# The output projection and the last mixed layer, moved into the loop over the heads of the second attention

## What was changed

The output projection, the last mixed layer and the stores become jobs of the plan, chunk by chunk: as soon as the four units of a chunk are finished, its 512 attended rows are transposed (`turn_out`), projected in two halves (`project`), normalized (`norm`), transposed again (`turn_xn`) and mixed in two halves (`mix`), through the same ring of two PSUM slots. For the first three chunks ScalarE takes the results out of PSUM and scales the normalized rows, and GpSimd adds them to x; for the last chunk VectorE does both. The inverse root is now worked out on VectorE from a first guess and three steps. The preferences of the plan are changed, and that of a score now depends on how much work ScalarE has queued.

```diff
+MIX_SCALE = 0.5 / float(np.sqrt(RANK))
...
+def inverse_root(nc, link, out, value, scratch):
+    bits = mybir.dt.int32
+    link(nc.vector.tensor_scalar(scratch.bitcast(bits), value.bitcast(bits), 1, None, ALU.arith_shift_right))
+    link(nc.vector.tensor_scalar(out.bitcast(bits), scratch.bitcast(bits), -1.0, ROOT_GUESS, ALU.mult, ALU.add))
+    for _ in range(3):
+        link(nc.vector.tensor_tensor(scratch, out, out, ALU.mult))
+        link(nc.vector.tensor_tensor(scratch, scratch, value, ALU.mult))
+        link(nc.vector.tensor_scalar(scratch, scratch, -0.5, 1.5, ALU.mult, ALU.add))
+        link(nc.vector.tensor_tensor(out, out, scratch, ALU.mult))
...
-PREFER = {"turn": -0.3, "finish": -0.3, "scores": -0.05, "maxima": 0.0, "values": 0.1}
+PREFER = {"turn": -0.2, "finish": -0.2, "scores": 0.0, "maxima": 0.0, "values": 0.05, "output": 0.0}
+SCORES_PER_LAG, LAG_LIMIT = 0.1, 1.7
+OUTPUT = (("turn_out", 0), ("project", 0), ("project", 1), ("turn_xn", 0), ("mix", 0), ("mix", 1))
+RING = ("maxima", "turn", "finish", "turn_out", "project", "turn_xn", "mix")
+ROOT_GUESS = float(0x5f3759df)
...
+def helped(n):
+    return n // NG < NCH - 1
...
-    while scored < GROUP * len(steps) or valued < len(steps) or len(finished) < units:
+    while outputs < len(OUTPUT) * NCH:
         choices = []
         free = slot_free[jobs % 2]
         for n in sorted(shift_at):
@@ -1389,13 +1406,22 @@
         for n in sorted(finish_at):
             if n not in finished:
                 choices.append((wide_start(max(free, finish_at[n]), "whole"), PREFER["finish"], "finish", n))
+        m = outputs // len(OUTPUT)
+        if m in output_at:
+            choices.append((wide_start(max(free, output_at[m][1]), "whole"), PREFER["output"], "output", NG * m + NG - 1))
+        for n, ready in norm_at.items():
+            choices.append((max(ready, vector_at - 0.5), 0.0, "norm", n))
+        for n, ready in scale_at.items():
+            choices.append((max(ready, scalar_at - 0.5), 0.0, "scale", n))
...
+                at = narrow_start(max(bank_free[scored % 3], ready_at[n]), (h % 2,))
+                queued = min(max(scalar_at - at - RESULT * 2, -LAG_LIMIT), LAG_LIMIT)
+                choices.append((at, PREFER["scores"] + SCORES_PER_LAG * queued, "scores", n))
...
+        if kind == "norm":
+            vector_at = max(vector_at, norm_at.pop(n))
+            out.append((vector_at, "vector", ("norm", n)))
+            vector_at += 5.0 if helped(n) else 6.5
+            if helped(n):
+                scale_at[n] = vector_at + SIGNAL
+            else:
+                output_at[n // NG] = (3, vector_at + SIGNAL)
+                out.append((vector_at + SIGNAL, "pool", ("bias", n)))
+            continue
+        if kind == "scale":
+            scalar_at = max(scalar_at, scale_at.pop(n))
+            out.append((scalar_at, "scalar", ("scale", n)))
+            scalar_at += 1.8
+            output_at[n // NG] = (3, scalar_at + SIGNAL)
+            pool_at = max(pool_at, scalar_at + SIGNAL)
+            out.append((pool_at, "pool", ("bias", n)))
+            pool_at += 2.7
+            continue
...
+        elif kind == "output":
+            m = n // NG
+            k = output_at.pop(m)[0]
+            what, part = OUTPUT[k]
+            turns = what in ("turn_out", "turn_xn")
+            end = ready = at + (1.0 if turns else 1.75)
+            half_free = [end, end]
+            out.append((at, "tensor", (what, n, jobs, part)))
+            if turns or helped(n):
+                scalar_at = max(scalar_at, end + RESULT)
+                out.append((scalar_at, "scalar", (what, n, jobs, part)))
+                scalar_at += 1.0 if turns else 0.55
+                slot_free[jobs % 2] = taken = scalar_at + SIGNAL
+                if turns:
+                    ready = taken
...
+            if all(i in finished for i in range(n // NG * NG, n // NG * NG + NG)):
+                output_at[n // NG] = (0, vector_at + SIGNAL)
...
-        attention_heads(core, scratch, first_query, key, v_one, attended)
-        attention_output(core, attended, w_o_t)
+        attention_heads(core, scratch, first_query, key, v_one, attended, w_o_t, out)
...
+                for event in plan["pool"]:
+                    kind, n, *a = event
+                    if kind == "bias":
+                        pool.wait_ge(s["xn_ready"], n // NG + 1)
+                        tiles = x[:, tiles_of(n), :]
+                        nc.gpsimd.tensor_tensor(tiles, tiles, core.half_bias[:].unsqueeze(1).broadcast_to([P, TPC, DIM]), ALU.add).then_inc(s["biased"], 1)
+                        continue
+                    if kind in ("project", "mix"):
+                        part, = a
+                        wait_slot(pool, part_place[kind, n, part])
+                        if kind == "mix":
+                            pool.wait_ge(s["biased"], n // NG + 1)
+                        tiles = x[:, tiles_of(n, part), :]
+                        nc.gpsimd.tensor_tensor(tiles, tiles, moved(kind, part), ALU.add).then_inc(s["added"], 1)
+                        continue
+                    kt, step = a
...
+                for n in range(NG - 1, len(UNITS), NG):
+                    if helped(n):
+                        sp.wait_ge(s["added"], added_by_pool["mix", n, 1])
+                    else:
+                        sp.wait_ge(s["slot_taken"], reads[place["mix", n]])
+                    sp.dma_start(rows_out[:, tiles_of(n), :], x[:, tiles_of(n), :]).then_inc(s["stored"], 16)
...
+                    elif kind in ("turn_out", "turn_xn"):
+                        r = a[0]
+                        if kind == "turn_out":
+                            pe.wait_ge(s["slot_taken"], finished_chunk(n))
+                        else:
+                            pe.wait_ge(s["xn_ready"], n // NG + 1)
+                        for k in range(ND):
+                            for i in range(TPC):
+                                of = attended[:, TPC * j + i] if kind == "turn_out" else xn[:, i]
+                                last = nc.tensor.transpose(slot[r % 2][:, k, i * P:(i + 1) * P], of[:, k * P:(k + 1) * P], core.ident)
+                        last.then_inc(s["filled"], 1)
+                    elif kind in ("project", "mix"):
+                        r, part = a
+                        turned, weights = (attended_t, w_o_t) if kind == "project" else (xn_t, core.mixed)
+                        wait_slot(pe, place["turn_out" if kind == "project" else "turn_xn", n])
+                        for i in range(2):
+                            for k in range(ND):
+                                last = nc.tensor.matmul(slot[r % 2][:, 0, i * DIM:(i + 1) * DIM],
+                                                        turned[:, k, (2 * part + i) * P:(2 * part + i + 1) * P],
+                                                        weights[:, k, :], start=(k == 0), stop=(k == ND - 1))
+                        last.then_inc(s["filled"], 1)
...
+                    elif kind == "project":
+                        r, part = a
+                        dve.wait_ge(s["filled"], r + 1)
+                        tiles = x[:, tiles_of(n, part), :]
+                        nc.vector.tensor_tensor(tiles, slot[r % 2][:, 0, :].rearrange("p (t d) -> p t d", d=DIM), tiles, ALU.add)\
+                          .then_inc(s["slot_taken"], 1)
+                    elif kind == "norm":
+                        if helped(n):
+                            dve.wait_ge(s["added"], added_by_pool["project", n, 1])
+                        else:
+                            dve.wait_ge(s["slot_taken"], reads[place["project", n]])
+                        for i in range(TPC):
+                            last = nc.vector.bn_stats(stats[:, i, :], x[:, TPC * j + i, :])
+                        link(last)
+                        for i in range(TPC):
+                            last = nc.vector.bn_aggr(moments[:, i, :], stats[:, i, :])
+                        link(last)
+                        link(nc.vector.tensor_scalar(var[:], moments[:, :, 1], LN_EPS, None, ALU.add))
+                        inverse_root(nc, link, rstd[:], var[:], scratch_var[:])
+                        if helped(n):
+                            nc.vector.scalar_tensor_tensor(offset[:], moments[:, :, 0], -1.0, rstd[:], ALU.mult, ALU.mult).then_inc(s["offset_ready"], 1)
+                            continue
+                        dve.wait_ge(s["filled"], place["turn_xn", n - NG] + 1)
+                        for i in range(TPC):
+                            last = nc.vector.tensor_scalar(xn[:, i, :], x[:, TPC * j + i, :], moments[:, i, 0:1], rstd[:, i:i + 1],
+                                                           ALU.subtract, ALU.mult)
+                        last.then_inc(s["xn_ready"], 1)
+                    elif kind == "mix":
+                        r, part = a
+                        dve.wait_ge(s["filled"], r + 1)
```

(74 more changed lines are left out.)

34 lines of the change are left out of this document (19 added, 15 removed).

## The computation

```python
def _L1_attn_ref(x, Wq, Wk, Wv, Wo):       # 16 heads of width 16, causal, S = 2048, E = 256
    ...
    scores = jnp.einsum('bhsd,bhtd->bhst', q, k) * attn_scale
    scores = jnp.where(causal, -jnp.inf, scores)
    probs = jax.nn.softmax(scores, axis=-1)
    out = jnp.einsum('bhst,bhtd->bhsd', probs, v)
    out = out.transpose(0, 2, 1, 3).reshape(B, S, E)
    return out @ Wo.T

def _L1_ffn_ref(x, factors, bias):         # rank 8
    mixed = jnp.einsum('btd,rde->bte', x, factors)
    return mixed / math.sqrt(rank) + bias
...
x = x + _L1_attn_ref(_layernorm(x, axis=-1), L1_attn_Wq, L1_attn_Wk, L1_attn_Wv, L1_attn_Wo)
x = x + 0.5 * _L1_ffn_ref(_layernorm(x, axis=-1), L1_ffn_factors, L1_ffn_bias)
```

## The kernel as it stood

| what | value |
|---|---|
| median of three runs | 1953.37 us (1953.34 to 1963.35) |
| the profiled execution | 1954.15 us, its span 1952.4 us |
| TensorE (PE) busy over the span | 1731.2 us, 89% |
| VectorE (DVE) busy | 1529.0 us, 78% |
| ScalarE (ACT) busy | 1179.7 us, 60% |
| GpSimd (POOL) busy | 983.2 us, 50% |

### Profiler output for the unedited kernel

How to read it: one execution, slowest core, us unless ns; L and a number is a source line. 1 busy time by engine, 2 the same in 40 slices (tenths; PEclk the granted TensorE clock), 3 DMA queues, 4 the chain that set the end, 5 groups by cost and what they waited for, 6 DMA issues and landing times. The chain is left out here.

```text
span 1952.4 us, 27188 instructions
## 1 busy us (share of the span) xinstructions
PE 1731.2 (89%) x9368; PEld 1005.0 (51%) x9368; DVE 1529.0 (78%) x2236; ACT 1179.7 (60%) x2043; POOL 983.2 (50%) x820
## 2 busy tenths in 40 slices
PE   4667899999999999999999997557978999999996
PEld 3544555555555565565555653456644444444445
DVE  6763888998898888988889887776658888887716
ACT  1145787776876777777778774111323577777760
POOL 0004798897896988979879886011401000010110
PEclk8786999999999999999999999677968899999988
DMA  3200000000000000000000000111430200200001
GB/s 100 63 16 24 1 1 1 15 1 15 1 1 15 1 6 10 1 15 1 0 7 1 1 1 3 45 46 38 97 55 2 33 2 2 34 2 2 2 2 43
DMA packets 26697, 34.34 MB, mean 18 GB/s; under 512 B 5312, under 2 KB 19648, under 8 KB 26432
## 3 DMA queue, kind: packets, MB, share of 16 engines
q1 hardware_dynamic: 25360, 31.28, 6.7%
q10 hardware_dynamic: 1200, 1.31, 0.2%
HBM read 26.03 MB, written 6.29 MB: 17 GB/s over the span
## 5 line engine op out<-in xcount | busy, mean ns | idle before, releaser
L1208 POOL TENSOR_TENSOR lath_summed<-lath_summed,lath_held 128x512 f32<-128x512 f32 x392 | 524.8, 1339 | 54.4 <-ACT lath_held L1114 27.5
L1922 ACT ACTIVATE atth_probs<-atth_score 128x512 f32<-128x512 f32 (+3 forms) x640 | 293.3, 542 | 156.4 <-PE atth_score L1841 154.1
L1279 DVE TENSOR_TENSOR lath_held<-lath_held,lath_shift 128x1024 f32<-128x1024 f32 (+2 forms) x352 | 331.2, 968 | 24.6 <-PE lath_shift L1027 15.0
L1108 ACT ACTIVATE lath_held<-lath_score 128x1024 f32<-128x1024 f32 (+2 forms) x352 | 283.7, 828 | 105.1 <-DVE lath_largest L1232 51.5
L1881 DVE TENSOR_REDUCE atth_maxima<-atth_slot 128x2 f32<-128x1024 f32 (+3 forms) x288 | 285.9, 1041 | 53.5 <-PE atth_slot L1824 52.5
L1114 ACT ACTIVATE lath_held<-lath_held 128x1024 f32<-128x1024 f32 (+2 forms) x352 | 292.6, 861 | 48.7 <-DVE lath_held L1279 47.1
L1014 PE MATMUL lath_out<-lath_held,lat_latent 128*64 128x512 f32 (+1 forms) x1152 | 302.9, 591 | 8.0 <-ACT lath_held L1114 4.3
L998 PE MATMUL lath_score<-lath_query_hi,lat_key_hi 128*128 128x512 f32 x576 | 246.7, 428 | 22.8 <-ACT lath_held L1108 17.7
L1769 POOL TENSOR_SCALAR_AFFINE_SELECT atth_probs<-atth_probs 128x512 f32<-128x512 f32 x64 | 40.6, 635 | 433.9 <-ACT atth_probs L1922 433.9
L1003 PE MATMUL lath_score<-lath_query_hi,lat_key_lo 128*128 128x512 f32 x576 | 231.0, 401 | 0.0
L1232 DVE TENSOR_TENSOR lath_largest<-lath_score,lath_largest 128x1024 f32<-128x1024 f32 (+2 forms) x240 | 211.5, 881 | 17.6 <-PE lath_score L1003 12.6
(11 more groups left out here) (345 smaller groups left out, 2920.6 us busy)
## 6 DMA issues: line engine op xcount, KB each, us to landing
att_first_query<-att_scratch SPq DMA_DIRECT2D x12, 256.0 KB, 9.1
atth_query<-att_scratch SPq DMA_DIRECT2D x12, 256.0 KB, 8.9
ffn_a_w<-in_L_ffn_W SPq DMA_DIRECT2D x2, 1024.0 KB
lat_raw_out<-in_L_attn_w_out SPq DMA_DIRECT2D x8, 256.0 KB, 2.7
lat_rope<-in_c_rope_feature SPq DMA_DIRECT2D x1, 2048.0 KB, 10.8
ffn_b_w<-in_L_ffn_W SPq DMA_DIRECT2D x2, 1024.0 KB, 7.1
mix_a_factors<-in_L_ffn_factors SPq DMA_DIRECT2D x8, 256.0 KB, 4.3
att_scratch<-attp_high SPq DMA_DIRECT2D x4, 512.0 KB, 2.8
```

Source lines behind the costliest of these rows:

```text
L1108: nc.scalar.activation(part_columns(slot(n), tiles, q0), part_columns(score_bank[n % 2], tiles, q0), ACT.Copy)\
L1208: nc.gpsimd.tensor_tensor(total, total, slot(n)[:, i, :], ALU.add).then_inc(s["tiles_summed"], 1)
L1279: nc.vector.tensor_tensor(columns, columns, added, ALU.subtract)\
L1922: nc.scalar.activation(probs[:, step % PROB_STEPS, h, q0:CH], score_bank[u % 3][:, q0:CH], ACT.Exp, scale=SCALE1)\
```

## Measured

About level: a run takes 0.45% less time than it did.

| kernel | median | executions | ratio to the kernel before |
|---|---|---|---|
| before | 1961.57 us | 20, 1951.46 to 1972.61 | |
| after | 1950.83 us | 20, 1948.59 to 1954.85 | 0.9955 (0.9942 to 0.9968) |

The change makes the kernel faster by 0.45% by the ratio (0.32 to 0.58%), 8.8 us of 1961.57; the two medians lie 10.7 us apart. The profile of the kernel before, span 1952.4 us, is of an execution of 1954.15 us, nearly the shortest, while most of its executions took some 10 us more, so differences between profiles and between medians are given apart.

The account below looks back on a forecast made before the run. The prediction took TensorE to bound the middle of the heads, with a serial tail after the last unit. Heads 18 us longer less 31 us of tail made 13 us faster: 1940 us, range 1922 to 1960 us.

Parts of the forecast that it names:

- That the middle of the heads is bound by TensorE: Middle of the heads: TensorE bounds the kernel, drawn busy for 99.48 of 100 us, VectorE for 83.89, ScalarE for 72.59.
- Heads longer by 18 us (30 for the work, 12 saved): Heads: 30 us longer for three chunks' moved TensorE work, less 12 us for filled gaps and the new order.
- 10 us of TensorE for each chunk: Output work: projection 14.0 us, mixing 14.0, two transpose sets 5.91 each, 40 us in all, 10 us a chunk.
- Tail shorter by 31 us (56 to 25): Behind the last unit: only one chunk's serial work is left, 25 us in place of 56.
- 5 us to the last store and a lower clock together: End of the tail: an estimated 5 us for the last store and a lower clock, within the 25 us.
- Faster by 13 us, 1953 to 1940: Whole kernel: 18 us longer heads less 31 us of tail, 13 us faster; over 0.5% faster had chance 0.58.
- The way to the other side, output jobs that make others wait: Two-slot ring in the heads: 18 output jobs each cost 1 us more, ranking fills nothing; heads grow 48 us, time 1970 us.

## Afterwards

### Why the gain came, and why it is not the one that was forecast

**The main cause.** The change does two things at once, and they pull apart. The new order of the heads (new preferences, and scores ranked by ScalarE's queue), put alone into the kernel before, took it from 1963.2 to 1937.9 us; which of the two parts brings it was not separated. Planning the output projection and the last mixed layer into the heads, with the old preferences, took it from 1963.3 to 1970.8 us, and on top of the ranking from 1937.9 to 1950.8 us. The measured gain of 0.45% is what 25 us of new order leave after 13 us of loss by the moved work. Of the 25 us some 15 stand between the traces (spans of 1952.4 and 1937.1 us) and between the shortest executions (1951.5 and 1936.6). The other 10 us come from the kernel before, which took some 10 us more at a lower granted clock in most of its executions; with the new order one of four did, too few to say how often. The loss by the moved work is 12 to 13 us by either measure with the new order, and 12.4 us between the shortest executions with the old one. (With the ranking, below, means the kernel before with this new order alone.)

**That the middle of the heads is bound by TensorE: half right.** TensorE is drawn busy for 99.48 of 100 us, but the same work was done 17 us sooner between the row maxima of the fifth and of the last unit by nothing but another order (321 us in place of 338; a unit is 512 queries times four heads), so part of that busy time was waiting. And VectorE had little room as well. Units of the largest chunk took 41 to 43 us before and 40.0 us with the ranking, VectorE then being busy for 49.12 of 55 us; whatever stops its row maxima there also ends up in the time. Chunk 0's projection shows it in the changed kernel (timeline):

```profile
1697.50 3.72 PE L2002 MATMUL atth_slot<-att_w_o_t,atth_attended_t 128*128 128x256 f32 x16
1697.61 0.26 DVE L2049 RECIPROCAL atth_inverse<-atth_slot 128x16 f32<-128x16 f32 x1 [0.17 <-PE atth_slot L1983]
1697.90 0.42 DVE L2051 TENSOR_TENSOR att_attended<-atth_slot,atth_inverse 128x256 f32<-128x256 f32 x1
...
1701.69 2.36 DVE L2025 TENSOR_REDUCE atth_maxima<-atth_slot 128x2 f32<-128x1024 f32 x2 [3.36 <-PE atth_slot L1946]
...
1703.96 1.40 DVE L2066 BATCH_NORM_STATS2 atth_stats<-x 128x6 f32<-128x256 f32 x4
...
1708.80 0.16 DVE L2074 SCALAR_TENSOR_TENSOR atth_offset<-atth_moments,atth_rstd 128x4 f32<-128x4 f32 x1
1708.88 4.61 DVE L2025 TENSOR_REDUCE atth_maxima<-atth_slot 128x2 f32<-128x1024 f32 x4
```

Both halves of the projection hold both slots, so VectorE sits idle for 3.36 us. Then the norm keeps it from maxima for 4.9 us (1703.96 to 1708.88), 3.15 us of it in sixteen chained operations on 4 elements a partition, one every 0.2 us. Together 8.3 us. The unit in which this falls took 38.6 us; with the output jobs of the first three chunks left out the same unit took 30.4 us, 8.2 us less, VectorE being busy for 4.3 us less and idle for 3.8 us less. The first two lines are the end of the row maxima of one unit and of the next in the changed kernel, the other two those with the jobs left out:

```profile
1678.21 0.22 DVE L2031 TENSOR_REDUCE atth_row_max<-atth_maxima 128x16 f32<-128x64 f32 x1
1716.79 0.22 DVE L2031 TENSOR_REDUCE atth_row_max<-atth_maxima 128x16 f32<-128x64 f32 x1
```

```profile
1665.85 0.22 DVE L2029 TENSOR_REDUCE atth_row_max<-atth_maxima 128x16 f32<-128x64 f32 x1
1696.28 0.22 DVE L2029 TENSOR_REDUCE atth_row_max<-atth_maxima 128x16 f32<-128x64 f32 x1
```

The prediction had counted 3.5 us of TensorE for these jobs, and nothing for the norm on VectorE.

**Around chunk 0's transposes more is lost than their 2 us.** In the changed kernel they run at 1520.86 us. VectorE waits 2.39 us behind them, and the granted clock rises later. Windows of 5 us, with the first three chunks left out, and then the changed kernel:

```profile
1520.00:1525.00 5.00, 3.67 (x13) 1.92 (x13) 4.50 (x7) 0.00 (x0) 0.00 (x0) 0.50 0.11 34
1525.00:1530.00 5.00, 5.00 (x22) 2.31 (x19) 4.63 (x5) 4.05 (x8) 0.00 (x0) 0.50 1.10 128
1530.00:1535.00 5.00, 5.00 (x32) 2.15 (x32) 3.46 (x3) 3.41 (x7) 0.00 (x0) 0.93 1.09 117
1535.00:1540.00 5.00, 5.00 (x42) 2.24 (x35) 4.61 (x6) 3.87 (x8) 0.00 (x0) 1.00 0.38 44
```

```profile
1520.00:1525.00 5.00, 3.60 (x17) 2.50 (x16) 1.91 (x4) 1.02 (x1) 0.00 (x0) 0.50 0.04 10
1525.00:1530.00 5.00, 4.60 (x19) 2.19 (x21) 5.00 (x5) 3.24 (x7) 0.00 (x0) 0.50 1.04 141
1530.00:1535.00 5.00, 5.00 (x24) 1.66 (x18) 2.58 (x3) 2.69 (x6) 0.00 (x0) 0.50 1.09 118
1535.00:1540.00 5.00, 5.00 (x22) 1.83 (x20) 2.66 (x3) 2.08 (x4) 0.00 (x0) 0.50 0.46 51
1540.00:1545.00 5.00, 5.00 (x35) 2.76 (x37) 3.73 (x4) 3.64 (x7) 0.00 (x0) 0.87 0.01 3
```

With the transposes there, TensorE is drawn busy for 4.60 us of 1525 to 1530 us and stays at 0.50, the 1.2 GHz level, until 1540 us; without them it is back at 0.93 from 1530 us. In the 10 us from 1530 to 1540 us VectorE is busy for 5.24 us in place of 8.07. That unit took 46.5 us in place of 40.0. That the transposes are what held the clock down is not shown: these are single traces, and in two traces of one and the same order the clock of an earlier unit came back at about 1465 us in one and 1475 us in the other, at a price of 4.5 us. The Trainium skill ("TensorE: Matmul & The Clock Gate", "What's actually happening") says that the throttled state is the default and that activity releases it. The trace agrees as to the order of things, with 0.50 in the thinly used stretch ahead (TensorE busy for 7.09 of 10 us from 1505 us) and 1.00 in the full one from 1545 us; the 10 us between are drawn full as well and still have 0.50. How much of the 6.5 us is the clock and how much the order was not isolated: with the output jobs held back until after the last maxima this unit took 39.7 us, which undoes both at once. These two units make 14.7 of the 25.3 us by which the stretch from the fifth unit's row maxima to the last's is longer with the moved jobs (346.1 us in place of 320.8). The other 10.6 us lie in units in which TensorE and VectorE run none of the moved jobs, and are not explained; the largest part, 2.8 us, is in the seventh unit, where one window of 5 us has a granted clock of 0.66.

**Heads longer by 18 us (30 for the work, 12 saved): right in the sum, both parts too small.** The heads are counted from the first row maxima to the last division. Measured are 18.5 us. Ranking alone made the heads 14.9 us shorter (461.3 to 446.4 us), and the moved chunks 33.4 us longer (to 479.8 us). The trace with the ranking alone has that one unit of 15.6 in place of 11 us, at the lower clock; against a trace of the same order without this, 442.9 us, the parts are 18.4 and 36.9 us. So the sum came out by luck as well: two terms were each too small by 3 to 7 us and cancel. But 10 us of TensorE for each chunk is not the price in every place. For three chunks, against heads without their jobs whose trace has the same fourth unit (442.9 us with one of 11 us, 446.4 us with one of 15.6 us):

| where the three chunks' work is done | heads, us | without it | more, for three chunks | for one |
|---|---|---|---|---|
| as early as possible, among the maxima | 493.0 | 446.4 | 46.6 | 15.5 |
| as in the change | 479.8 | 442.9 | 36.9 | 12.3 |
| all after the last maxima | 474.8 | 446.4 | 28.4 | 9.5 |
| in stages of its own behind the heads (tail of four chunks less tail of one, 56.9 less 30.4) | | | 26.5 | 8.8 |

The old tail was not the waste it looked like. There each product cycles through four PSUM banks of its own and TensorE runs through it without a gap (13.98 us for each of the two, no idle time), and the norm is done for all rows at once. The whole tail of 57 us is 14 us a chunk only if it is divided by four; by the difference above, what the second to fourth chunk add is 8.8 us each (a tail of one chunk was measured only in its new form, so this is the old form of four less the new form of one). A chunk moved into the heads must cost less than that to pay, and in none of the three orders did it. With all the jobs after the last maxima it came near: 9.5 us a chunk in the heads and 3.2 us more tail, 1942.4 us against 1937.9 with the ranking alone, which is within the spread of the two.

**Tail shorter by 31 us (56 to 25): this is the step that failed, the term was mis-sized.** The tail is the time from the last division to the end. Measured are 22.9 us, from 57.1 to 34.2. The last chunk alone, with the other three left out, has a tail of 30.4 us and not 25. The forecast gave an estimated 5 us to the last store and a lower clock together. At granted clocks of 0.68, 0.58 and 0.50 the two products and the transposes between took 5.38, 6.30 and 1.94 us; at full clock groups of the same shape took 3.69, 3.69 and 1.06 us, so the clock is 5.2 us by itself. The windows of the two products in the changed kernel (granted clock third from the end):

```profile
1923.10:1928.50 5.40, 5.37 (x16) 4.14 (x16) 0.69 (x1) 0.00 (x0) 0.00 (x0) 0.68 0.25 82
1938.80:1945.10 6.30, 6.29 (x16) 4.76 (x16) 0.69 (x1) 0.00 (x0) 0.00 (x0) 0.58 0.00 0
```

And from the last addition, which ends at 1945.82 us, to the end of the span, 1949.8 us, the store takes another 4.0 us. Together that is 9.2 us in place of 5. The other 3.8 us, from 30.4 to 34.2, are not the last chunk's at all: chunk 2's mixing runs until 1919.90 us, 4.3 us after the last division, and the last chunk's rows wait for the buffer that it uses: their copy starts 6.3 us after the last division, in place of 2.4 us with the other chunks left out. That came of the plan, which put chunk 2's jobs last. For the moved work by itself the forecast had 30 less 31, a gain of 1 us. Against the kernel with the ranking alone it is 33.4 less 22.7, a loss of 10.7 us, and 12.7 us between the spans, as 2.0 us lie ahead of the heads, where the two kernels are alike.

**Faster by 13 us, 1953 to 1940: right in direction, too large.** Between the profiles the kernel is 2.6 us faster: 22.9 us less tail, 18.5 us more heads, and 1.8 us more ahead of them, where nothing was changed. Of the 10.4 us missing from the 13, 8.1 are the tail's. The 10.7 us between the medians look nearer, but that is no merit of the sum: the starting point of 1953.37 us was the median of three executions, of a kernel whose median over twenty proved to be 1961.57 us. The forecast time of 1940 us is 10.8 us short of the 1950.83 us measured.

**The way to the other side, output jobs that make others wait: it was there, and smaller.** It had each of 18 jobs cost 1 us more than its work and the ranking fill nothing, which gave 1970 us. Without the ranking the kernel with the planned output took 1970.8 us. That agreement is chance: the forecast went up by 17 us from 1953.4, the measurement by 7.5 us from 1963.3, and with the ranking the moved work cost 3 to 7 us more than TensorE's 30 us, not 18.

### What to carry to other kernels

Before moving a serial tail under a busy stage, price the tail by what one more chunk adds to it (8.8 us here), not by its length over its chunks (14 us), and price the stage by all engines that are nearly full, not by the fullest. When a change reorders and moves at once, run the reordering alone: here it was worth 25 us by the medians (15 us between the shortest executions), and hid a loss of 12 to 13 us. A TensorE row at 99% does not say that the order is as good as it can be; look at how long the engines that it feeds wait for it. And take the starting point from more than three executions: here the three gave 1953.4 us, and twenty gave 1961.6.

### What the runs showed of the hardware

The granted clock was the surprise. The same program, the kernel before, took 1954.1 us at a mean granted clock of 0.933, 1963.2 at 0.923 and 1976.5 at 0.915, though the mean clock does not fix the time: 0.929 went with 1953.2 us and with 1961.4 us. In the changed kernel the level stayed at 0.50 for 10 us in which TensorE is drawn busy for 5.00 of 5.00 us twice, and in an execution of 1988 us of the changed kernel with the old preferences for 20 us, from 1475 to 1495 us, drawn busy for 20.00, so a busy row in the profile is not yet the full clock. Two traces with one order of the heads, one of them of a kernel that leaves out the output work of three chunks behind it, differed most in this: TensorE, drawn busy for 10.00 us from 1465 us in both, had 0.51 with 55 recorded products in one and 0.96 with 98 in the other. And the last two products of the program, behind waits of 2.36 and 1.20 us and with one of 7.13 us between them, took 5.38 and 6.30 us at granted clocks of 0.68 and 0.58, where sixteen instructions of the same shape had taken 3.69 us at 1.00 some 25 us earlier.
